# Causal mask of the row maxima on VectorE, one reciprocal a batch, layer norms on ScalarE

### What does this kernel compute?

```python
x = x + xattn(layernorm(x), ctx, ctx, Wq, bq, Wk, bk, Wv, bv, Wo, bo)
x = x + ffn(layernorm(x), w_gate, w_up, w_down)

# xattn
q, k = rope(heads(query @ Wq.T + bq)), rope(heads(key @ Wk.T + bk))
v = heads(value @ Wv.T + bv)
scores = einsum('bhsd,bhtd->bhst', q, k) / sqrt(32)
scores = where(triu(ones((S, S), bool), k=1), -inf, scores)
attn = softmax(scores, axis=-1)
out = einsum('bhst,bhtd->bhsd', attn, v)
return merge(out) @ Wo.T + bo
```

### What does the change do?

- The 128x128 mask product on `a_sc` goes; the maximum becomes an instruction that adds a causal mask (zeros, then the triangle, from SBUF) to the scores in PSUM, writes them back and takes the maximum. Two blocks of 256 columns that shared one instruction now take two. The mask product on `a_sct` stays.
- The denominators of all four groups of a batch gather in one bank (`sel` has ones in 8 of a head's 32 columns, others for each group). One reciprocal a batch reads them there, and a shuffle on VectorE spreads them for each group before the product. The output operand has one buffer instead of two.
- Both normalisations go from VectorE to ScalarE as scale and bias; GpSimd computes the bias in two more small instructions.
- TURN is another order, with steps `inv` and `spread` instead of `nrm`.

```diff
--- before
+++ after
@@ the order of the steps @@
+LOWEST = -3.0e38
 TURN = (
...
 )
@@ -338,8 +339,9 @@
...
         pt = sb("pt", [P, 10, S], F32)
-        rden, att = sb("rden", [P, S], F32), sb("att", [P, S], F32)
-        aop = [sb(f"aop{k}", [P, 2, C, S], F16) for k in range(2)]
+        rden, att = sb("rden", [P, S], F32), sb("att", [P, C, S], F32)
+        spread = sb("spread", [P, S], F32)
+        aop = sb("aop", [P, 2, C, S], F16)
@@ -349,8 +351,10 @@
...
         ident16, identb = sb("ident16", [P, P], F16), sb("identb", [P, P], BF16)
-        mask_s, mask_t = sb("mask_s", [P, P], BF16), sb("mask_t", [P, P], BF16)
-        ones = sb("ones", [P, D], F32)
+        causal = sb("causal", [P, S], BF16)
+        mask_t = sb("mask_t", [P, P], BF16)
+        sel = sb("sel", [P, HG, D], F32)
+        shift, shift2 = sb("shift", [P, 2, ST], F32), sb("shift2", [P, 2, ST], F32)
@@ -487,15 +492,17 @@
...
                 pool.memset(identb[:], 0.0).then_inc(s_const, 1)
-                pool.memset(mask_s[:], 0.0).then_inc(s_const, 1)
+                pool.memset(causal[:], 0.0).then_inc(s_const, 1)
                 pool.memset(mask_t[:], 0.0).then_inc(s_const, 1)
-                pool.memset(ones[:], 1.0).then_inc(s_const, 1)
+                pool.memset(sel[:], 0.0).then_inc(s_const, 1)
                 pool.wait_ge(s_const, 7)
+                for g in range(HG):
+                    pool.memset(sel[:, g, g * D // HG:(g + 1) * D // HG], 1.0).then_inc(s_const, 1)
...
                                        pattern=[[-1, P]], channel_multiplier=1).then_inc(s_const, 1)
-                pool.affine_select(out=mask_s[:], in_=mask_s[:], compare_op=ALU.is_ge, fill=MASKED, base=0,
+                pool.affine_select(out=causal[:, S - P:], in_=causal[:, S - P:], compare_op=ALU.is_ge, fill=MASKED, base=0,
@@ -505,12 +512,15 @@
...
                         pool.tensor_scalar(rstd[:], mv[:, :, 1], EPS, None, ALU.add).then_inc(s_rstd, 1)
+                        pool.tensor_scalar(shift[:, 0], mv[:, :, 0], -1.0, None, ALU.mult).then_inc(s_rstd, 1)
+                        after(pool, s_rstd, "rstd", t, less=2)
+                        pool.tensor_tensor(rstd[:], rstd[:], power[:], ALU.pow).then_inc(s_rstd, 1)
                         after(pool, s_rstd, "rstd", t, less=1)
-                        pool.tensor_tensor(rstd[:], rstd[:], power[:], ALU.pow).then_inc(s_rstd, 1)
+                        pool.tensor_tensor(shift[:, 1], shift[:, 0], rstd[:], ALU.mult).then_inc(s_rstd, 1)
...
                             two = float(np.array([M_DOWN, M_DOWN], np.float16).view(np.float32)[0])
-                            pool.wait_ge(s_rstd, 2)
+                            pool.wait_ge(s_rstd, 4)
@@ -528,9 +538,12 @@
...
                         pool.tensor_scalar(rstd2[:, st:st + 1], mv2[:, st, 1:2], EPS, None, ALU.add).then_inc(s_rstd2, 1)
+                        one = slice(st, st + 1)
+                        pool.tensor_scalar(shift2[:, 0, one], mv2[:, st, 0:1], -1.0, None, ALU.mult).then_inc(s_rstd2, 1)
+                        after(pool, s_rstd2, "rstd2", t, st, less=2)
+                        pool.tensor_tensor(rstd2[:, one], rstd2[:, one], power[:, 0:1], ALU.pow).then_inc(s_rstd2, 1)
                         after(pool, s_rstd2, "rstd2", t, st, less=1)
-                        pool.tensor_tensor(rstd2[:, st:st + 1], rstd2[:, st:st + 1], power[:, 0:1],
-                                           ALU.pow).then_inc(s_rstd2, 1)
+                        pool.tensor_tensor(shift2[:, 1, one], shift2[:, 0, one], rstd2[:, one], ALU.mult).then_inc(s_rstd2, 1)
@@ -540,6 +553,11 @@
...
                         act.activation(cp[:, 0], ct[:], ACT.Copy, scale=X_UP).then_inc(s_chi, 1)
+                    elif kind == "norm":
+                        after(act, s_rstd, "rstd", t)
+                        for st in range(ST):
+                            act.activation(xt[:, st], xt[:, st], ACT.Identity, bias=shift[:, 1, st:st + 1],
+                                           scale=rstd[:, st:st + 1]).then_inc(s_xn, 1)
@@ -583,15 +601,19 @@
...
                         after(act, s_pv, "pv", t, g, 2)
-                        after(act, s_aolo, "ao_low", *back(t, g, 1, HG))
-                        act.activation(att[:], ps_o[:], ACT.Copy).then_inc(s_pvread, 1)
-                        act.activation(rden[:], ps_d[:], ACT.Copy).then_inc(s_pvread, 1)
+                        after(act, s_aolo, "ao_low", t - 1, g)
+                        act.activation(att[:, g], ps_o[:], ACT.Copy).then_inc(s_pvread, 1)
...
                         g = arg[0]
-                        after(act, s_norm, "nrm", t, g)
-                        after(act, s_full, "out", t - 2, ST - 1)
-                        act.activation(aop[t % 2][:, 0, g], att[:], ACT.Identity,
-                                       bias=b_v[:, g:g + 1]).then_inc(s_aohi, 1)
+                        after(act, s_norm, "spread", t, g)
+                        after(act, s_full, "out", t - 1, ST - 1)
+                        act.activation(aop[:, 0, g], att[:, g], ACT.Identity, bias=b_v[:, g:g + 1]).then_inc(s_aohi, 1)
+                    elif kind == "nrm2":
+                        st = arg[0]
+                        after(act, s_rstd2, "rstd2", t, st)
+                        after(act, s_xn2out[st % 2], "xn2_store", *back(t, st, 2, ST))
+                        act.activation(xn[st % 2][:], res[st % 2][:], ACT.Identity, bias=shift2[:, 1, st:st + 1],
+                                       scale=rstd2[:, st:st + 1]).then_inc(s_xn2, 1)
@@ -611,12 +633,6 @@
...
                             dve.bn_aggr(mv[:, st], stats[:, st]).then_inc(s_ln, 1)
-                    elif kind == "norm":
-                        after(dve, s_rstd, "rstd", t)
-                        after(dve, s_ln, "ln", t)
-                        for st in range(ST):
-                            dve.tensor_scalar(xt[:, st], xt[:, st], mv[:, st, 0:1], rstd[:, st:st + 1],
-                                              ALU.subtract, ALU.mult).then_inc(s_xn, 1)
@@ -654,14 +670,11 @@
...
                         bank = sc[(at(s_sfull, "scores", t, g, u) - 1) % 2]
-                        pair, unit = u // 5, heads_blocks(u // 5, False)[u % 5]
-                        if unit[0][1] == 1:
-                            last = dve.tensor_reduce(mx[:, 1, 2 * pair:2 * pair + 2],
-                                                     bank[:].rearrange("p (j t) -> p j t", j=2), AXX, ALU.max)
-                        else:
-                            for j, sbt, col in unit:
-                                last = dve.tensor_reduce(mx[:, sbt, j:j + 1],
-                                                         bank[:, col:col + (sbt + 1) * P], AXX, ALU.max)
+                        for j, sbt, col in heads_blocks(u // 5, False)[u % 5]:
+                            w = (sbt + 1) * P
+                            last = dve.tensor_tensor_reduce(bank[:, col:col + w], bank[:, col:col + w],
+                                                            causal[:, S - w:], 1.0, LOWEST, ALU.add, ALU.max,
+                                                            accum_out=mx[:, sbt, j:j + 1])
@@ -671,16 +684,22 @@
...
                                                  ALU.mult, ALU.subtract).then_inc(s_m, 1)
-                    elif kind == "nrm":
+                    elif kind == "inv":
+                        after(dve, s_pv, "pv", t, HG - 1, 2)
+                        after(dve, s_spread, "spread", t - 1, HG - 1)
+                        dve.reciprocal(rden[:], ps_d[:]).then_inc(s_inv, 1)
+                    elif kind == "spread":
                         g = arg[0]
+                        after(dve, s_inv, "inv", t)
+                        after(dve, s_norm, "spread", *back(t, g, 1, HG))
+                        dve.stream_shuffle(spread[:], rden[:], [g * D // HG] * D).then_inc(s_spread, 1)
+                        after(dve, s_spread, "spread", t, g)
                         after(dve, s_pvread, "pv_take", t, g)
-                        dve.reciprocal(rden[:], rden[:]).then_inc(s_norm, 1)
-                        after(dve, s_norm, "nrm", t, g, less=1)
-                        dve.tensor_tensor(att[:], att[:], rden[:], ALU.mult).then_inc(s_norm, 1)
+                        dve.tensor_tensor(att[:, g], att[:, g], spread[:], ALU.mult).then_inc(s_norm, 1)
...
                         after(dve, s_aohi, "ao_high", t, g)
-                        dve.scalar_tensor_tensor(aop[t % 2][:, 1, g], att[:], b_v[:, g:g + 1], aop[t % 2][:, 0, g],
+                        dve.scalar_tensor_tensor(aop[:, 1, g], att[:, g], b_v[:, g:g + 1], aop[:, 0, g],
@@ -693,12 +712,6 @@
...
                         dve.bn_aggr(mv2[:, st], stats2[:, st]).then_inc(s_ln2, 1)
-                    elif kind == "nrm2":
-                        st = arg[0]
-                        after(dve, s_rstd2, "rstd2", t, st)
```

(77 more changed lines are left out.)

### Where does the old version spend its time?

One profiled execution on the slowest core, in us unless ns is written; L12 is line 12 of the kernel. 1 busy time (PEld: TensorE's weight loads), 2 busy tenths in 40 slices (PEclk: granted clock), 3 DMA queues, 4 the chain that ended last, 5 costly groups with the idle time before them and its releaser, 6 DMA issues. The chain is left out here.

```text
span 1814.0 us, 25387 instructions
## 1 busy us (share of the span) xinstructions
PE 1532.9 (85%) x9616; PEld 751.5 (41%) x9616; DVE 1334.1 (74%) x1798; ACT 931.6 (51%) x1188; POOL 184.7 (10%) x203
## 2 busy tenths in 40 slices
PE   1389999999999999998499999899989300799997
PEld 1144545455555555553244444344434100344443
DVE  7588998999999999896345554399999756534433
ACT  2134645454545545453222333399989899524322
POOL 0132031312131221202000000000000000000000
PEclk9999999999999999999799999899999755899999
DMA  5423222324232322213654542477723277445443
GB/s 187 155 57 92 57 77 90 99 65 119 64 116 67 117 71 61 77 59 110 238 192 175 214 173 113 189 285 292 292 110 119 110 258 248 162 151 189 140 172 113
DMA packets 99085, 257.37 MB, mean 142 GB/s; under 512 B 13344, under 2 KB 38176, under 8 KB 95392
## 3 DMA queue, kind: packets, MB, share of 16 engines
q1 hardware_dynamic: 98976, 255.91, 41.0%
HBM read 143.40 MB, written 87.03 MB: 127 GB/s over the span
## 5 line engine op out<-in xcount | busy, mean ns | idle before, releaser
L1560 PE MATMUL d_bank<-w_up_down,d_op 128*128 128x512 f16 x1152 | 250.1, 380 | 132.4 <-DVE d_op L1520 132.4
L864 PE MATMUL u_bank<-u_xp,w_up_down 128*128 128x512 f16 x1152 | 254.3, 384 | 19.0 <-ACT u_stage L1235 10.5
L864 PE MATMUL g_bank<-g_xp,g_w 128*128 128x512 f16 x1152 | 252.5, 381 | 20.5 <-DVE g_xp L1058 20.5
L581 ACT ACTIVATE a_pt<-a_sct 128x512 f32<-128x512 f32 x320 | 182.6, 595 | 135.8 <-PE a_sct L795 135.2
L1560 PEld LDWEIGHTS d_bank<-w_up_down,d_op 128*128 128x128 f16 x1152 | 113.0, 98 | 269.5 <-DVE d_op L1520 132.9
L663 DVE TENSOR_REDUCE a_mx<-a_sc 128x1 f32<-128x512 f32 (+2 forms) x384 | 178.0, 503 | 27.0 <-PE a_sc L771 25.6
L864 PEld LDWEIGHTS u_bank<-u_xp,w_up_down 128*128 128x128 f16 x1152 | 113.4, 99 | 159.6 <-ACT u_stage L1235 12.9
L864 PEld LDWEIGHTS g_bank<-g_xp,g_w 128*128 128x128 f16 x1152 | 113.1, 98 | 155.4 <-issue 23.3
L769 PE MATMUL a_sc<-a_ks,a_qs 96*128 96x512 f16 (+3 forms) x512 | 133.6, 303 | 14.9 <-DVE a_mx L663 11.1
L1033 ACT ACTIVATE g_stage<-g_bank 128x512 f32<-128x512 f32 x96 | 56.5, 596 | 157.2 <-PE g_bank L864 157.2
L1102 DVE TENSOR_REDUCE g_top<-g_stage 128x1 f32<-128x1536 f32 x32 | 56.1, 1753 | 109.4 <-ACT g_stage L1033 109.4
(11 more groups left out here) (153 smaller groups left out, 2503.2 us busy)
## 6 DMA issues: line engine op xcount, KB each, us to landing
scratch_g_raw<-g_stage SPq DMA_DIRECT2D x32, 768.0 KB, 3.3
u_raw<-scratch_g_raw SPq DMA_DIRECT2D x32, 768.0 KB, 4.7
scratch_u_raw<-u_stage SPq DMA_DIRECT2D x32, 768.0 KB, 3.5
p_raw<-scratch_u_raw SPq DMA_DIRECT2D x32, 768.0 KB, 4.2
d_raw<-scratch_u_raw SPq DMA_DIRECT2D x32, 768.0 KB, 4.4
a_ks<-a_qkp SPq DMA_DIRECT2D x192, 64.0 KB, 2.0
a_qs<-a_qkp SPq DMA_DIRECT2D x192, 64.0 KB, 2.0
a_xt<-in_x SPq DMA_DIRECT2D x8, 1024.0 KB, 5.5
```

What stands on the lines that cost most here:

```text
L581: act.activation(pt[:, EXP_UNITS[e]], sct[(at(s_tfull, "exp", t, g, e) - 1) % 2][:], ACT.Exp, scale=EXP_SCALE).then_inc(s_exp, 1)
L864: last = pe.matmul(bank, left(a, c), right(z, c), start=n == 0, stop=n == 3 * chunks - 1)
L1560: last = pe.matmul(banks[st][:].rearrange("p (r n) -> p r n", r=C), op[:, c, a, j, cols], w[:, rows_of, z, ic % C, :], start=(c, j, a, z) ...
```

### What were the times without the change?

| | |
|---|---|
| Time, median of 3 | 1814.8 us |
| Profiled execution: its time, its span | 1815.75 us, 1814.0 us |
| TensorE busy (products, loads) | 1532.9 us (85%), 751.5 us (41%) |
| VectorE busy | 1334.1 us (74%) |
| ScalarE busy | 931.6 us (51%) |
| GpSimd busy | 184.7 us (10%) |

### Did it help?

The kernel now needs 1.7% less time.

The changed kernel takes 1784.28 us (median of four runs, 1782.08 to 1787.83) against 1815.45 us before: a ratio of 0.9831, with a 95% interval of 0.9814 to 0.9849. The profiled execution has a span of 1780.5 us against 1814.0.

A forecast was written before the change was run, and what follows sets the result against it. The prediction took TensorE as the bound, VectorE close behind: eight batches save 8 x 3.7 = 30 us, shorter waits a few us more, and the last batch pays about 5 us. It forecast 1786 us, between 1768 and 1804.

The forecast's parts named there:

- TensorE is the bound and VectorE keeps room: In attention, TensorE stays the bound at about 85.4 us a batch, while VectorE needs 79.5 us.
- The mask products cost 3.7 us a batch, 30 us: TensorE loses 64 mask products a batch at about 0.057 us each: 3.7 us, or 30 us over eight batches.
- Waits give back a few us: Slack on VectorE gives back a few us of TensorE's waits for the maxima.
- The last batch pays about 5 us: At the end of attention, all four groups wait for one reciprocal, which costs about 5 us.
- The fused maximum costs 0.1 us more: On VectorE, each of 64 fused add-and-maximum instructions a batch takes 0.1 us more than the plain one's 679 ns.
- eight more starts: On VectorE, eight more maximum instructions a batch, at 0.15 us a start, add 1.2 us.

### Why was the prediction right, and where its account was not?

The forecast was 1786 us; the measured time is 1784.28 us. Direction and size were right. The account held in its main line, that TensorE loses work and stays the bound while VectorE is relieved enough to follow. One step of it was wrong, and several of its terms were off and offset each other, so that landing within 2 us is partly luck. "A batch" below is one of eight in attention, "relief" the three reciprocals and the normalisations that VectorE loses.

**Main cause of the outcome.** TensorE and VectorE together set the pace of attention, and the change makes room on both: TensorE loses the mask product, VectorE three of four reciprocals and the norms. The mask alone moved onto VectorE left the time at 1812.9 us (ratio 0.9998 to the kernel before, 0.9985 to 1.001), with TensorE at 95.6% and VectorE at 97.4% of 200 to 700 us. The relief and the new order, with mask and maximum as before, took 1802.3 us (ratio 0.9944), with TensorE at 100%. Both together took 1784.3 us (ratio 0.9831). The first gives nothing, the second 11 us, both 31: 18 to 20 us of the gain (by the times or by the ratios) appear only when the mask product leaves a TensorE that VectorE no longer holds up. How the 11 us divide between the single reciprocal, the normalisations and the new order, no run separates.

**"TensorE is the bound and VectorE keeps room": half right.** TensorE is the bound after, at 99.9% busy. But the prediction gave VectorE 79.5 us of a batch of 85.4 and took the rest for slack. With the norms alone put back on VectorE, about 5.0 us a batch, the kernel took 1803.0 us, 18.7 more, at a VectorE busy share of 96.2%: a batch grew by 1.7 us, 12 us in seven, and the first batch's last reciprocal came 7.7 us later. So at 94.6% only part of what was left was room. A maximum that comes late stalls TensorE behind two score banks: two more reciprocals a batch, 6.7 us of work, cost 8.2 us a batch with both engines under 95% busy (1846.6 us in all), and beside one of them TensorE stood idle for 3.16 us. The step that failed is to read the idle share of VectorE as room.

**"The mask products cost 3.7 us a batch, 30 us": too high.** With the products put back and VectorE left alone, the kernel took 1805.9 us: 21.6 us, and 3.0 us a batch (86.1 against 83.1). Why a product costs less than the 0.057 us at which long products follow each other stays open.

**"Waits give back a few us": too low.** With the mask product on TensorE and the plain maximum in either kernel, a batch went from 88.3 to 86.0 us by relief and order, as TensorE's busy share rose from 97.8 to 100%. Over seven batches this is 16 us.

**"The last batch pays about 5 us": too low.** From the last reciprocal to the next stage it is 41.7 us instead of 30.9, 10.8 us more: 7.6 of them lie ahead of the output product, as four groups are spread, multiplied and split one behind the other, and 3.2 behind it. Left out was the start: the first batch's last reciprocal comes 12.0 us earlier, and 7.7 of these go when the norms return to VectorE. The two ends nearly cancel.

**"The fused maximum costs 0.1 us more": too high, for the right sum.** The prediction added 6.4 us a batch for this and 1.2 for eight more starts. By the medians from start to start, the fused maximum costs 25 ns more at 512 columns, 9 at 384, 51 at 128 and 74 on each block of 256 that used to share an instruction: 2.5 us a batch in all, since the 141 ns read of the result runs under the next instruction. VectorE still needs 78.6 us a batch (94.6% of 83.1), near the 79.5 forecast, because other instructions became longer: the product with the cosines went from a mean of 762 to 904 ns (150 to 800 us before, 150 to 770 after). It takes 0.68 us where no GpSimd product runs beside it, in both kernels; 8 of 55 overlapped one before, 18 of 54 after.

**Open.** The unchanged stages behind attention took 947.9 us in the changed kernel's profile against 943.5; in the other kernels with the new order they took 944.9 to 950.2, and with the mask moved alone 942.5. Each is one profile, and four runs of the changed kernel lie 5.8 us apart, so this may be no more than spread. No run here tells.

### What carries over to other kernels?

Where two engines pass buffers back and forth and both are busy nearly all the time (97.8% and 94.7% here), price a change by both: work taken from one alone became waits here, and paid only when the other got room too. The idle share of an engine is not all room; how late the handed-over step may come, with the few buffers between the two, decides. A step that is gathered to once a batch also gathers its cost at the end of the last batch, so price the tail by the chain of what now stands behind it.

### What did the hardware show that was not expected?

The read of a fused reduction's result has a row of its own of 141 ns, and adding it to the sum overstated VectorE by about 9 us a batch (64 x 141 ns): in 433 of 474 cases it starts together with the next instruction, and without these rows VectorE's busy time from 200 to 700 us is 471.5 instead of 472.8 us.

VectorE products of 128x512 with two inputs in SBUF take 0.68 to 0.69 us alone and up to 1.77 us when a GpSimd product runs at the same time. The GpSimd product is longer too: 1.70 us below, 1.26 us at 819.12 us in the same kernel, where VectorE stands idle. From the timeline of the kernel after:

```profile
431.57 1.70 POOL L532 TENSOR_TENSOR a_rot<-a_rot,a_sin 128x512 f32<-128x512 f32 x1 [6.12 <-DVE a_rot L653]
432.05 1.77 DVE L665 TENSOR_TENSOR a_qkp<-a_tmp,a_qkp 128x512 f16<-128x512 f32 x1
433.23 3.39 POOL L536 TENSOR_TENSOR a_res<-a_res,a_bo 128x512 f32<-128x512 f32 x2
433.74 1.75 DVE L658 TENSOR_TENSOR a_tmp<-a_tmp,a_cos 128x512 f32<-128x512 f32 x1
435.53 1.64 DVE L661 TENSOR_TENSOR a_tmp<-a_tmp,a_rot 128x512 f32<-128x512 f32 x1
```

The first product of VectorE ends at 433.82 us, 0.55 us after the GpSimd product that it overlaps (433.27), as if most of it had waited for that one; the last ends at 437.17, again 0.55 us after the two of GpSimd (436.62). The Trainium skill, page "SBUF — State Buffer", section "Who interferes with whom", states that a VectorE instruction with two SBUF inputs contends with a GpSimd instruction that reads SBUF; by that rule the six instructions above (the third row counts two) would hinder each other, and the trace agrees: by their ends they take turns. The fused maximum, with one input in PSUM and one in SBUF, stayed between 324 and 735 ns over all its widths from 200 to 700 us; of the 118 of 512 columns from 150 to 770 us, 24 overlapped a GpSimd product and took 703 ns in the mean, the others 711.
